# One block for attention and feed-forward, with three feed-forward tiles started on three of four batches

### Which function is being tuned?

```python
x = _layernorm(x + self_attention(x))                 # 32 heads of 16
x = _layernorm(x + cross_attention(rmsnorm(x), ctx))  # 32 heads on 8 key heads, 1444 keys
x = _layernorm(x + ffn(x))

def ffn(x):
    gate = einsum('bsh,oh->bso', x, gate_wq * gate_scale[:, None])   # int weights, 1792 x 512
    up   = einsum('bsh,oh->bso', x, up_wq * up_scale[:, None])
    h = silu(gate) * up
    return einsum('bsh,oh->bso', h, down_wq * down_scale[:, None])   # 512 x 1792
```

### Which lines change?

The body of `feed_forward` becomes functions (`load_first`, `sync`, `tensor`, `scalar`, `vector`, `pool`) that the engines of `attend` call in the same block. The feed-forward's tiles are cut into units: tiles 0, 1 and 2 for the tokens of batches 0 to 2, the same three tiles for batch 3, then 11 tiles for all tokens. The chain of the last batch stands between the first three units. The first weights are loaded during the last part of the attention, into the place of a key buffer that is free by then. TensorE and VectorE wait for `low_flag` and branch on it inside the block; the flag's two places in the order of steps are one step earlier. The chain's results all go to one PSUM bank, and the outputs of batches 2 and 3 change their banks.

```diff
+        PRE = 3
+        UNITS = [(tile, 0, BATCH - 1) for tile in range(PRE)] + [(tile, BATCH - 1, BATCH) for tile in range(PRE)]
+        UNITS += [(tile, 0, BATCH) for tile in range(PRE, TILES)]
...
+        def load_first(sp):
+            sp.dma_start(gs[:, :], gscale).then_inc(scale_in, 16)
+            sp.dma_start(us[:, :], uscale).then_inc(scale_in, 16)
+            for n in range(STAGES):
+                load_weights(sp, n)
+            sp.dma_start(ds[:, :], dscale.partition_broadcast(SEQ)).then_inc(ds_in, 16)
...
+            gate(0)
+            turn_outputs(PARTS - 1)
+            up(0)
+            turn_tokens(BATCH - 1)
+            gate(1)
+            project(BATCH - 1)
+            up(1)
+            outputs(0)
+            gate(2)
+            turn_normed(BATCH - 1)
+            up(2)
+            outputs(1)
+            x2_split()
+            held = range(len(UNITS) - (1 if low else HOLD), len(UNITS))
+            for j in range(PRE, len(UNITS)):
+                gate(j)
+                up(j)
+                if j - 1 not in held:
+                    outputs(j - 1)
...
+            chain_outputs(PARTS - 1)
+            chain_tokens(BATCH - 1)
...
+            hidden(0)
+            chain_residual(BATCH - 1)
+            hidden(1)
+            chain_norm(BATCH - 1)
...
+            chain_normed(BATCH - 1)
+            hidden(2)
+            for j in range(PRE, len(UNITS)):
...
+                hidden(j)
+            ends()
...
-        LOW_AT, FLAG_AT = 7 * KT + 4, 7 * KT + 9
+        LOW_AT, FLAG_AT = 7 * KT + 3, 7 * KT + 8
...
                 if h == LOW_AT // KT:
 
+                    for i in range(PAIRS):
+                        sp.wait_ge(st_full[i], KT * (PARTS - 2))
+                    ffn.load_first(sp)
                     sp.wait_ge(size_col_done, 1)
...
+            sp.wait_ge(low_flag_done, 1)
+            ffn.sync(sp, pv_done, STEPS)
...
+                if s == STEPS:
+                    pe.wait_ge(low_flag_done, 1)
+                    none_low = ffn.none_low(pe)
                 if s > 0:
                     values(s - 1)
...
-            for kind, at in last:
-                fill[kind](at)
...
+            with pe.If(none_low):
+                ffn.tensor(pe, False, turn_outputs, turn_tokens, project, turn_normed, x2_split)
+            with pe.Else():
+                ffn.tensor(pe, True, turn_outputs, turn_tokens, project, turn_normed, x2_split)
```

More of the change, by code:

```diff
@@ new lines, with __init__, feed_forward, build @@
+class FeedForward:
+    def __init__(self, sync, load_first, tensor, scalar, vector, pool, none_low):
+        self.sync, self.load_first, self.tensor, self.scalar, self.vector, self.pool, self.none_low = (
+            sync, load_first, tensor, scalar, vector, pool, none_low)
+def feed_forward(nc, y, down_h, raw, lows, x2, x2T_h, x2T_l, gate_h, up_h, low_flag, gate_in, gscale, up_in, uscale, down_in, dscale, y_out):
+    def build(m, ctx, minus_half, eps):
+        def sb(name, shape, dt):
+            return ctx.enter_context(nc.sbuf_tensor("f_" + name, shape, dt))
+        def sem(name):
+            return ctx.enter_context(nc.semaphore("f_" + name))
+        TILES = FFN // P
+        PIECES = 3
+        STAGES = m.STAGES
+        HOLD = m.HOLD
+        ADDED_BY_POOL = (0, 2)
+        NORMED = (1, 0, 3, 2)
+        Y_BANK = (0, 1, 3, 2)
+        PRE = 3
+        UNITS = [(tile, 0, BATCH - 1) for tile in range(PRE)] + [(tile, BATCH - 1, BATCH) for tile in range(PRE)]
+        UNITS += [(tile, 0, BATCH) for tile in range(PRE, TILES)]
+        WEIGHTS = []
+        for tile in range(TILES):
+            WEIGHTS.append(("down", tile))
+            late = EARLY + tile // 2
+            if late < TILES:
+                WEIGHTS.append((("gate", "up")[tile % 2], late))
+        ready = {weight: n + 1 for n, weight in enumerate(WEIGHTS)}
+        stage, gs, us, ds, act_g, hid, hid_h, hid_l, late_h = m.stage, m.gs, m.us, m.ds, m.act_g, m.hid, m.hid_h, m.hid_l, m.late_h
+        ps_g, ps_u, ps_y = m.ps_g, m.ps_u, m.ps_y
+        stats = sb("stats", [SEQ, BATCH, 6], F32)
+        mv = sb("mv", [SEQ, BATCH, 2], F32)
+        ve = sb("ve", [SEQ, BATCH], F32)
+        rstd = sb("rstd", [SEQ, BATCH], F32)
+        shift = sb("shift", [SEQ, BATCH], F32)
+        scale_in = sem("scale_in")
+        ds_in = sem("ds_in")
+        w_in = [sem(f"w_in{i}") for i in range(STAGES)]
+        w_high = sem("w_high")
+        raw_in = [[sem(f"raw_in{i}_{k}") for k in range(PIECES)] for i in range(2)]
+        low_done = sem("low_done")
+        g_full = sem("g_full")
+        u_full = sem("u_full")
+        g_act = sem("g_act")
+        hid_done = sem("hid_done")
+        hid_high = sem("hid_high")
+        hid_split = sem("hid_split")
+        down_done = sem("down_done")
+        y_full = sem("y_full")
+        y_scaled = sem("y_scaled")
+        y_added = [sem(f"y_added{i}") for i in range(2)]
+        stats_done = sem("stats_done")
+        mv_done = sem("mv_done")
+        ve_done = sem("ve_done")
+        shift_done = sem("shift_done")
+        rstd_done = sem("rstd_done")
+        out_done = sem("out_done")
+        out_sent = sem("out_sent")
+        def high(kind, tile):
+            if kind == "down":
+                return down_h[:, tile, :]
+            if tile >= EARLY:
+                return late_h[:, ("gate", "up").index(kind), tile - EARLY, :]
+            return (gate_h if kind == "gate" else up_h)[:, tile, :]
+        def wait_ready(engine, kind, tile):
+            if (kind, tile) in ready:
+                engine.wait_ge(w_high, ready[kind, tile])
+        def made_ready_after(tile):
+            return range(ready["down", tile] - 1, ready.get(("down", tile + 1), len(WEIGHTS) + 1) - 1)
+        KINDS = ("gate", "up", "down")
+        sources = dict(zip(KINDS, (gate_in, up_in, down_in)))
+        def none_low(engine):
+            return engine.value_load(low_flag[0:1, 0:1], min_val=0, max_val=1) == 0
+        def load_weights(sp, n):
+            kind, tile = WEIGHTS[n]
+            if n >= STAGES:
+                sp.wait_ge(w_high, n - STAGES + 1)
+            sp.dma_start(stage[:, n % STAGES, :], sources[kind][tile]).then_inc(w_in[n % STAGES], 16)
+        def load_first(sp):
[4 more added lines that the diff above has]
+            sp.dma_start(ds[:, :], dscale.partition_broadcast(SEQ)).then_inc(ds_in, 16)
+        def sync(sp, pv_done, steps):
+            def send_all():
+                for n, b in enumerate(NORMED):
+                    sp.wait_ge(out_done, n + 1)
+                    sp.dma_start(y_out[b], y[:, b, :]).then_inc(out_sent, 16)
+                sp.wait_ge(out_sent, 16 * BATCH)
+            with sp.If(none_low(sp)):
+                for n in range(STAGES, len(WEIGHTS)):
+                    load_weights(sp, n)
+                send_all()
+            with sp.Else():
+                sp.wait_ge(pv_done, steps)
+                for j, (tile, first, end) in enumerate(UNITS):
+                    for piece, kind in enumerate(KINDS):
+                        if j >= 2:
+                            sp.wait_ge(low_done, (j - 2) * PIECES + piece + 1)
+                        sp.dma_start(raw[:, j % 2, piece, :], sources[kind][tile]).then_inc(raw_in[j % 2][piece], 16)
+                    if first == 0:
+                        for n in made_ready_after(tile):
+                            if n >= STAGES:
+                                load_weights(sp, n)
+                send_all()
+        def tensor(pe, low, turn_outputs, turn_tokens, project, turn_normed, x2_split):
+            def weights(j, piece):
+                wait_ready(pe, KINDS[piece], UNITS[j][0])
+                if low:
+                    pe.wait_ge(low_done, j * PIECES + piece + 1)
+                return high(KINDS[piece], UNITS[j][0]), lows[:, j % 2, piece, :]
+            def features(ps, j, piece):
+                tile, first, end = UNITS[j]
+                tokens = slice(first * SEQ, end * SEQ)
+                out = ps[:, j % 2, 0:(end - first) * SEQ]
+                w_high, w_low = weights(j, piece)
+                for c in range(CH):
+                    cols = slice(c * P, (c + 1) * P)
+                    nc.tensor.matmul(out, w_high[:, cols], x2T_h[:, c, tokens], start=c == 0, stop=False)
+                    done = nc.tensor.matmul(out, w_high[:, cols], x2T_l[:, c, tokens], start=False, stop=not low and c == CH - 1)
+                    if low:
+                        done = nc.tensor.matmul(out, w_low[:, cols], x2T_h[:, c, tokens], start=False, stop=c == CH - 1)
+                return done
+            def gate(j):
+                if j >= 2:
+                    pe.wait_ge(hid_done, j - 1)
+                features(ps_g, j, 0).then_inc(g_full, 1)
+            def up(j):
+                features(ps_u, j, 1).then_inc(u_full, 1)
+            def output(j, b):
+                tile, first, end = UNITS[j]
+                w_high, w_low = high(KINDS[2], tile), lows[:, j % 2, 2, :]
```

(177 more changed lines are left out.)

324 lines of the change are left out of this document (32 added, 292 removed).

### What did one profiled run look like?

One profiled execution on the slowest core, in us unless ns is written; L12 is line 12 of the kernel. 1 busy time (PEld: TensorE's weight loads), 2 busy tenths in 40 slices (PEclk: granted clock), 3 DMA queues, 4 the chain that ended last, 5 costly groups with the idle time before them and its releaser, 6 DMA issues. The chain is left out here.

```text
span 578.4 us, 8698 instructions; the slowest of 8 cores (574.6 to 578.4 us)
## 1 busy us (share of the span) xinstructions
PE 515.4 (89%) x3161; PEld 350.5 (61%) x3161; DVE 335.2 (58%) x596; ACT 289.8 (50%) x467; POOL 146.8 (25%) x178
## 2 busy tenths in 40 slices
PE   4979898798888858999999999999999997599992
PEld 4956676576666536555556555655556433588881
DVE  3752454534576654987787878788777201333345
ACT  4303544344353110567786777758776883232222
POOL 2212867957485318020001000010100000000003
PEclk9989999899898987999999999999999998799997
DMA  8761565675642619937166281926311100341101
GB/s 221 214 191 35 156 178 148 145 153 129 154 128 67 111 49 157 96 101 146 55 103 113 57 144 41 162 58 115 100 55 40 52 1 1 92 142 54 56 1 59
DMA packets 35079, 59.00 MB, mean 102 GB/s; under 512 B 9929, under 2 KB 20874, under 8 KB 35034
## 3 DMA queue, kind: packets, MB, share of 16 engines
q1 hardware_dynamic: 29418, 48.18, 37.5%
q10 hardware_dynamic: 5616, 10.23, 7.0%
HBM read 49.10 MB, written 9.19 MB: 101 GB/s over the span
## 5 line engine op out<-in xcount | busy, mean ns | idle before, releaser
L1423 ACT ACTIVATE c_prob<-c_ps_st 120x800 f32<-120x800 f32 (+1 forms) x192 | 156.6, 838 | 80.3 <-PE c_ps_st L1333 76.3
L1453 DVE TENSOR_REDUCE c_pmax<-c_ps_mx 128x1 f32<-128x480 f32 (+1 forms) x252 | 150.7, 651 | 33.1 <-PE c_ps_mx L120 32.7
L1347 PE MATMUL c_ps_pv<-c_prob,vaug 120*17 120x400 f32 (+1 forms) x768 | 83.2, 505 | 0.4 <-ACT c_prob L1423 0.4
L981 POOL TENSOR_TENSOR e_cx_l<-e_cx_f,e_cx_h 128x480 fp32r<-128x480 f32 (+1 forms) x48 | 60.3, 1267 | 31.8 <-ACT e_cx_h L752 30.7
L1333 PE MATMUL c_ps_st<-c_qst,kst 128*120 128x400 f32 (+1 forms) x144 | 40.8, 375 | 0.2
L1333 PE MATMUL c_ps_st<-qst,kst 128*120 128x400 f32 (+1 forms) x144 | 40.4, 362 | 0.0
L1333 PEld LDWEIGHTS c_ps_st<-c_qst,kst 128*120 128x120 f32 (+1 forms) x144 | 22.5, 182 | 26.5 <-issue 12.6
L120 PE MATMUL c_ps_mx<-kst,c_qst 96*128 96x480 f32 (+3 forms) x108 | 37.5, 399 | 0.2
L1576 POOL CAST gate_h<-c_stage 128x512 fp32r<-128x512 int32 x12 | 7.4, 616 | 119.2 <-DMA c_stage<-gate 119.1
L1333 PEld LDWEIGHTS c_ps_st<-qst,kst 128*120 128x120 f32 (+1 forms) x144 | 24.2, 182 | 18.0 <-issue 15.3
L752 ACT CAST e_cx_h<-e_cx_f 128x480 fp32r<-128x480 f32 (+1 forms) x36 | 21.4, 599 | 26.3 <-PE e_ps_v L634 26.3
(11 more groups left out here) (225 smaller groups left out, 1062.8 us busy)
## 6 DMA issues: line engine op xcount, KB each, us to landing
e_cx_f<-ctxT SPq DMA_DIRECT2D x32, 240.0 KB, 4.0
kst<-kparts_scratch SPq DMA_DIRECT2D x36, 180.5 KB, 6.2
e_cx_f<-ctxT SPq DMA_DIRECT2D x16, 242.0 KB, 3.4
f_stage<-down SPq DMA_DIRECT2D x14, 256.0 KB, 2.7
c_stage<-gate ACTq DMA_DIRECT2D x13, 256.0 KB, 3.6
c_stage<-up ACTq DMA_DIRECT2D x13, 256.0 KB, 2.7
c_stage<-down ACTq DMA_DIRECT2D x13, 256.0 KB, 2.8
e_stage<-wqkv SPq DMA_DIRECT2D x6, 512.0 KB, 6.3
```

The source lines that it names most:

```text
L981: nc.gpsimd.tensor_tensor(cx_l[:, n % CX, 0:w], cx_f[:, n % CF, 0:w], cx_h[:, n % CX, 0:w].bitcast(F32), ALU.subtract).then_inc(cx_split, 1)
L1347: done = nc.tensor.matmul(ps_pv[32 * c:32 * c + VW, 0:REP * SEQ], vaug[0:KTN[k], b, k, GROUPS * part + c, :], prob[0:KTN[k], s % 2, c, :], ...
L1423: nc.scalar.activation(prob[0:KTN[k], s % 2, 2 * pair:2 * pair + 2, :], ps_st[0:KTN[k], pair, :, 0:REP * SEQ], ACT.Exp).then_inc(exp_done[ ...
L1453: nc.vector.reduce_max(out, scores, AX.X).then_inc(mx_read, 1)
```

### How fast was the old version?

| kernel before | value |
|---|---|
| median of 3 runs | 580.7 us |
| profiled execution | 580.18 us |
| span of its slowest core (core 2) | 578.4 us |
| spans of the 8 cores | 574.6 to 578.4 us |
| PE busy | 515.4 us, 89% |
| DVE busy | 335.2 us, 58% |
| ACT busy | 289.8 us, 50% |
| mean granted TensorE clock, core 2 | 0.961 |
| 484 to 506 us of core 2: PE busy, granted clock | 14.03 us of 22.00, 0.69 |
| 516 to 560 us of core 2: PE busy, granted clock | 44.00 us of 44.00, 1.00 |

### Did it help?

Run time went down by 1.4%.

| | before | after |
|---|---|---|
| median | 580.4 us (4 runs, 580.1 to 581.13) | 572.34 us (4 runs, 570.47 to 574.72) |
| ratio, 95% interval | | 0.9861 (0.9823 to 0.99) |
| profiled execution | 580.18 us | 572.19 us |
| its slowest core | core 2, 578.4 us | core 0, 570.4 us |
| last values of the attention to last feed-forward matmul, start to start | 85.06 us (83.7 to 85.1 over the cores) | 75.13 us (75.10 to 75.13 over the cores) |

The change is faster by 1.4%.

The account below looks back on a forecast made before the run. The prediction took one chain of latencies at the seam to bound the kernel. 580.7 - 17.7 + 2.7 + 1.3 + 2.3 + 1.0 + 0.9 + 0.8 = 572.0 us, range 569.0 to 576.8.

Parts of the forecast that it names:

- The 17.7 us taken away: At the seam from attention to feed-forward: 15.8 us of gap and 1.9 us of half-clock first tile would go.
- The chain's own work, put back at the full clock: TensorE still does the last batch's projection, about 2.7 us, and three groups of transposes, about 1.3 us.
- The cut of three tiles into 300 and 100 tokens: First feed-forward tiles: 0.14 us for 300 columns and 0.09 for 100, 0.05 more for each of 48 pairs, 2.3 us.
- The waits left in the chain: VectorE still sets the pace at the projection's operands and at the norm; 1.0 us allowed.
- The flag: TensorE wants it ahead of the last values, costing 0.9 us; reading it and branching, formerly within the gap, cost 0.8 us.
- The early loads are within these terms: At the seam, the early loads and the lost block exit were given no term of their own.
- The strongest way to a slower kernel: Early weight loads delay the flag's trip through DRAM, TensorE and ScalarE stand still; flag 11 us later would give 583 us.
- The milder form: A flag late by 2 to 4 us, the clock falling to half after the wait; why the range reaches 577.

### Why was the prediction right?

Forecast were 572.0 us in a range of 569.0 to 576.8; measured were 572.34 us, a ratio of 0.9861 (0.9823 to 0.99). The four runs lie between 570.47 and 574.72 us, so that the agreement to 0.3 us is closer than the measurement can tell, and in part luck.

The main cause is the one that the prediction named. Before, the last batch's chain of small dependent steps stood alone between attention and feed-forward, and on the slowest core TensorE idled for 8.6 of the 15.8 us between the last values and the first feed-forward matmul, and ran its projection and the first tile behind the chain at 1.2 GHz. Putting independent feed-forward matmuls between the chain's links shortened the stretch from the last attention values to the last feed-forward matmul from 85.06 to 75.13 us. With the flag made earlier than in the change the kernel took 571.50 us; with one block, the early loads and that early flag kept, but the chain put back alone ahead of whole tiles, it took 580.60 us, against 580.76 before. With the chain's gaps then filled with matmuls that nobody reads it took 576.55 us, and its stretch went from 84.40 to 80.50 us: so about 4 us of the gain are the clock that TensorE keeps, and 4 to 5 us are useful work done in idle time.

Three of the waits before, from TensorE's timeline on core 2 (start, length, engine, line, what, idle time ahead of it and what ended it); the others are 1.34 us ahead of the projection and 2.60 us ahead of the first tile:

```profile
483.46 0.64 PE L1356 MATMUL c_ps_mx<-c_ident,c_oT 128*100 128x128 f32 x4 [0.60 <-ACT c_oT L1415]
484.91 0.56 PE L1362 MATMUL c_ps_mx<-c_ident,c_otok 100*128 100x100 f32 x4 [0.81 <-DVE c_otok L1498]
...
495.47 0.56 PE L1362 MATMUL c_ps_mx<-c_ident,x 100*128 100x100 f32 x4 [3.21 <-DVE x L1535]
```

This agrees with the Trainium skill, "TensorE: Matmul & The Clock Gate", section "What's actually happening", which says that the throttled state is the default and that activity releases it: with the gaps filled with unread matmuls, the granted clock was 1.00 from the last values to the end of the chain, where it had been 0.71 with the gaps left idle.

Point by point:

- The 17.7 us taken away (15.8 us of gap between the last values and the first feed-forward matmul, 1.9 us of the first tile at the half clock) were right: the first feed-forward matmul now starts 0.80 us behind the start of the last values, without a gap, and the granted clock is 1.00 from there to 552 us.
- The chain's own work, put back at the full clock: the projection was to take 2.7 us and took 2.83; three groups of transposes were to take 1.3 us and took 1.0 (0.35, 0.32 and 0.34).
- The cut of three tiles into 300 and 100 tokens was mis-sized: I took 0.09 us for a matmul over 100 columns, it is 0.111 (0.138 for 300 columns and 0.182 for 400, as I had them). So the cut costs 0.067 us a pair, 3.2 us for 48 pairs, where I had 2.3 (my own 0.05 us a pair gives 2.4).
- The waits left in the chain, which I put down to VectorE ahead of the projection and of the norm, were mis-sized the other way: 0.3 us, all of it ahead of the projection, against 1.0.
- The flag: I gave 0.9 us for the wait for it, as its trip through DRAM takes as long as before while TensorE now wants it ahead of the last values, and 0.8 us for reading it and branching, 1.7 together. On the slowest core of the profiled execution it is 1.95 us: the flag was there 0.93 us behind the point at which exp would have let the values start, and the values followed 1.02 us behind the flag. But reading and branching were put wrongly, as a cost that is always there: with the flag's write sent 5.1 us earlier, no core waited for the flag, and the wait ahead of the last values was 0.38 us as before, with reading and branching in it. What the flag's wait is worth in the median stays open: that kernel's three runs took 571.16 to 574.41 us (median 571.5), which can't be told from the change's 570.47 to 574.72 (median 572.34).
- "The early loads are within these terms" passed over a term. Alone they bring nothing (580.60 us with the chain put back alone), but the new order needs them: with the scales and the first weights loaded after the last values, the changed kernel took 575.27 us and its stretch grew to 76.9 to 79.6 us, since VectorE waits for the scales ahead of the chain; on the slowest core TensorE stood 3.2 us for VectorE and then ran at the half clock for some 3.5 us. With the scales early and only the weights late, six of eight cores had the full gain in the stretch.
- The strongest way to a slower kernel, a flag held up by the early loads, did not come: its write took 6.7 to 15.1 us on the eight cores after, 7.1 to 14.8 before. The milder form, in which the clock falls behind a late flag, does exist: in the changed kernel with only the weights loaded late, a wait of 2.73 us on one core was followed by some 3 us at the half clock, which cost 1.4 us, and a wait of 1.74 us on another likewise cost 1.5 us. A wait of 1.96 us on a third cost no clock, and neither did the waits of 2.33 and 1.91 us in the profiled execution of the change.

The terms that I had over- and underrated cancel: 9.0 us added by forecast, 9.3 as measured (2.83, 1.0, 3.2, 0.3 and 1.95). With the 17.7 us that makes 8.4 us less, and the spans of the two slowest cores differ by 8.0. Inside the stretch the terms give 10.37 us and the trace 9.93; the other 0.44 us are in no term. The tail behind the last matmul, 0.4 us shorter, and the start of the last values, 0.4 us later apart from the flag, cancel and are scatter between cores.

What stays open: why ScalarE stood still for 4 to 5 us on four cores, and for 1.6 to 1.8 us on two more, when the loads were late and the flag early at once (579.96 us). With the loads late alone it did not, and with the flag early alone it did not, though the flag's write is under way beside the same work there too. In that kernel the write was sent 2.5 us earlier than with the early flag alone, and of its cores only the six on which the write took 13.3 us or more had a stop. Whether the earlier moment or the missing loads matter was not tested.

### What carries over to other kernels?

A chain of short dependent steps between two dense stages costs twice on this kernel: in idle time, and in the clock behind it; a filler of useless matmuls tells the two apart in one run and was itself a gain of 4 us here. When work is pulled ahead across such a seam, look for what its first instructions on each engine need (here two scale vectors of 7 KB), since a late small load now holds up the chain itself. Cutting tiles to make independent work had a price by the small piece here, not by the sum of columns (0.111 us for 100 columns, 0.182 us for 400): read it from the shortest matmul with its own weight load.

### What did the runs show that I had not expected?

- A write of 128 rows of 4 bytes to DRAM took 15.1 us to land (6.7 to 18.3 on other cores and kernels), the read back of the same 0.5 KB 2.9 us. The Trainium skill, "DMA: Bandwidth & Descriptors", section "Anatomy of one DMA — SWDGE (gpsimd) path", gives about 2 us as the fixed cost of a DMA that GpSimd issues, most of it the receipt from the memory. These two are issued by SyncE; the read is near that figure, the write is far above it, and the measurement decides.
- The last values of the attention came at times between 478.8 and 484.9 us on different cores and executions with no wait for the flag and no stop of ScalarE, and this spread of the earlier stages is as wide as the smaller effects that were looked for.
- Matmuls over 100 columns with weight loads of 128 x 128 between them start 0.11 us apart at 2.4 GHz, those over 300 columns 0.14 us.
